# Cross attention: transposed scores from a second pass, with the maximum as one more row, in 32-row and 32-column TensorE tiles

**Profiler page.** The page is one execution under the profiler, slowest core; times in us unless marked ns, Lnnn a source line. Parts: engine busy times, 40 slices in busy tenths (PEclk is TensorE's granted clock), DMA queues, the critical chain, the costliest instruction groups (busy, mean ns, idle before and its releaser), DMA issues. The chain is left out here.

```text
span 1155.5 us, 26071 instructions
## 1 busy us (share of the span) xinstructions
PE 1025.6 (89%) x10585; PEld 705.6 (61%) x10585; DVE 690.9 (60%) x1168; ACT 518.6 (45%) x1432; POOL 365.6 (32%) x386
## 2 busy tenths in 40 slices
PE   4777999999999999999998789799959999788887
PEld 1445566666667566665666568644837777654554
DVE  3146887788777987788777621111157777563333
ACT  1246666766667666766767211111023333212221
POOL 1133355634555354644555120100032211023000
PEclk9787999999999999999999889899979999799999
DMA  2000000000000000000000020400099200219991
GB/s 69 21 10 10 16 18 13 9 18 16 18 9 14 15 18 13 14 13 16 18 5 9 9 68 1 146 1 0 1 276 279 56 1 1 69 45 286 272 237 39
DMA packets 52997, 62.00 MB, mean 54 GB/s; under 512 B 5072, under 2 KB 45456, under 8 KB 52880
## 3 DMA queue, kind: packets, MB, share of 16 engines
q1 hardware_dynamic: 51024, 56.67, 17.7%
q0 software_dynamic: 768, 2.62, 0.8%
q10 hardware_dynamic: 1088, 1.05, 0.3%
HBM read 57.97 MB, written 2.36 MB: 52 GB/s over the span
## 5 line engine op out<-in xcount | busy, mean ns | idle before, releaser
L486 PE MATMUL psum<-arena 128*128 128x128 f32 (+2 forms) x2048 | 218.9, 254 | 11.5 <-DVE arena L948 7.7
L486 PEld LDWEIGHTS psum<-arena 128*128 128x128 f32 (+2 forms) x2048 | 194.2, 159 | 52.4 <-issue 31.7
L480 PE MATMUL psum<-arena 128*128 128x512 f32 x384 | 183.6, 608 | 9.9 <-DMA arena<-in_wk 8.1
L903 DVE SCALAR_TENSOR_TENSOR arena<-psum,arena 128x1016 f32<-128x1016 f32 x144 | 180.1, 1251 | 12.5 <-ACT arena L835 11.2
L1064 POOL TENSOR_TENSOR arena<-arena 128x512 f32<-128x512 f32 x64 | 81.4, 1273 | 251.3 <-ACT arena L797 172.9
L480 PEld LDWEIGHTS psum<-arena 128*128 128x128 f32 x384 | 67.7, 192 | 70.9 <-issue 61.4
L1534 ACT ACTIVATE arena<-psum,arena 128x256 f32<-128x256 f32 x128 | 53.7, 470 | 98.5 <-DVE arena L1477 98.5
L1421 PEld LDWEIGHTS psum<-arena 128*128 128x128 f32 x512 | 67.6, 193 | 29.5 <-issue 28.5
L805 ACT ACTIVATE arena<-psum 128x128 f32<-128x128 f32 x256 | 66.7, 275 | 22.4 <-PE psum L576 22.0
L499 PEld LDWEIGHTS psum<-arena 32*32 32x32 f16 x4096 | 35.0, 89 | 68.0 <-issue 61.0
L1393 PE MATMUL psum<-arena 128*128 128x512 f32 x128 | 67.9, 615 | 8.4 <-POOL arena L1380 8.4
(11 more groups left out here) (219 smaller groups left out, 1797.6 us busy)
## 6 DMA issues: line engine op xcount, KB each, us to landing
arena<-in_e_gate SPq DMA_DIRECT2D x16, 768.0 KB, 15.3
arena<-in_e_up SPq DMA_DIRECT2D x16, 768.0 KB, 16.4
arena<-in_e_down SPq DMA_DIRECT2D x16, 768.0 KB, 16.9
arena<-in_x SPq DMA_DIRECT2D x2, 1024.0 KB, 8.7
arena<-in_wk SPq DMA_DIRECT2D x16, 128.0 KB, 2.2
arena<-in_wq SPq DMA_DIRECT2D x16, 128.0 KB, 2.2
arena<-in_wv SPq DMA_DIRECT2D x16, 128.0 KB, 2.3
arena<-in_wo SPq DMA_DIRECT2D x1, 2048.0 KB, 8.3
```

What stands on the lines that cost most here:

```text
L480: last = nc.tensor.matmul(cols(dst, n), w[:, k, :], hT[:, k, n * HALF:(n + 1) * HALF], start=(k == 0), stop=(k == KD - 1))
L486: last = nc.tensor.matmul(dst[:, b, :], lhs(b), rhs(b), start=True, stop=True)
L903: nc.vector.scalar_tensor_tensor(conv[:, :, shift:], src[:, :, :P - shift], taps[:, 3 - shift:4 - shift], conv[:, :, shift:], ALU.mult, AL ...
```

**Old kernel.**

| what | us |
|---|---|
| median of 3 runs (1152.3 to 1157.51) | 1153.16 |
| profiled execution, its own time | 1157.42 |
| its span in the trace | 1155.5 |
| busy: TensorE matmuls / VectorE / ScalarE / GpSimd | 1025.6 / 690.9 / 518.6 / 365.6 |
| cross attention: first statistics on VectorE, at | 838.92 |
| first score matmul, at | 851.70 |
| first statistics of the expert section, at | 998.34 |
| window 887 to 905: TensorE / VectorE / ScalarE / GpSimd busy of 18.00 | 18.00 / 12.81 / 6.87 / 4.53 |

**Reference program.**

```python
def xattn(q, k, v, gamma):              # B, Dq, Lq = 8, 128, 256;  8 heads of 16 rows
    qh = q.reshape(B, 8, 16, 256); kh = k.reshape(B, 8, 16, 256); vh = v.reshape(B, 8, 16, 256)
    qk = einsum('bhdq,bhdl->bhql', qh, kh) * 16 ** -0.5
    sm = softmax(qk, axis=-1)
    return gamma * einsum('bhql,bhdl->bhdq', sm, vh).reshape(B, 128, 256)
...
x = x + xattn(layernorm(x), ctx, ctx, gamma)
```

**Modification.** The scores are computed twice. A first pass gives them with the queries on partitions, only for the maxima; it has one matmul per head, on the tile of 32 rows that holds two heads, with the other head's rows of the queries zeroed (`own`). The negated maxima are written to `nm`, transposed on TensorE, and added to the queries (`qa`) in a row of the other head; in that row the keys (`ca`) are set to one and the other head's other rows to anything that meets a zero. A second pass gives the scores with the keys on partitions and the maximum already subtracted. ScalarE takes the exponentials of 128x1024 at once, straight to the operand of the value matmul, so weights are no longer transposed or copied. The values have 32 output columns per tile; a second set of value matmuls with ones gives the sums, and the result comes out in the layout of `x1`.

```diff
-            def scores(b, par, un):
-                j, q = un // 2, un % 2
-                nc.tensor.matmul(bank(un % 2), yb[par][:, q * P:(q + 1) * P],
-                                 cm[par][:, 2 * j:2 * j + 2, :].rearrange("p o l -> p (o l)"),
-                                 start=True, stop=True).then_inc(s_done, 1)
...
+            def scores(b, u):
+                qh, cp = u // 2, u % 2
+                pe.wait_ge(y_made, 2 * b + 2)
+                need(pe, max_made, 4 * b + u - 1)
+                for slot, par in ((0, 1), (1, 0)):
+                    for i in range(2):
+                        r = slice((2 * cp + i) * C, (2 * cp + i + 1) * C)
+                        last = nc.tensor.matmul(bank(2 * (u % 2) + i)[:, slot * D:(slot + 1) * D], yq[par][b % 2][r, qh * P:(qh + 1) * P],
+                                                cb[r, b, :], start=True, stop=True, tile_position=((2 * cp + i) * C, 0))
+                last.then_inc(s_done, 1)
...
-            def transposes(b, un):
...
+            def scores_T(b, par, cp):
+                pe.wait_ge(qa_made, 2 * b + par + 1)
+                pe.wait_ge(ca_made, 2 * b + par + 1)
+                need(pe, exp_made, 4 * b + 2 * par + cp)
+                for l in range(2):
+                    for i in range(2):
+                        r = slice((2 * cp + i) * C, (2 * cp + i + 1) * C)
+                        last = nc.tensor.matmul(bank(4 + i)[:, l * D:(l + 1) * D], ca[par][b % 2][r, l * P:(l + 1) * P], qa[par][r, :],
+                                                start=True, stop=True, tile_position=((2 * cp + i) * C, 0))
+                last.then_inc(sT_done, 1)
+
+            def values(b, par, part):
+                pe.wait_ge(exp_made, 4 * b + 2 * par + 2)
+                for l in range(2):
+                    for c in range(NC):
+                        lhs = ones[par] if part else vT[par][b % 2][:, l, c * C:(c + 1) * C]
+                        last = nc.tensor.matmul(val[c * C:(c + 1) * C, part * D:(part + 1) * D], lhs, pT[par][:, c, l, :],
+                                                start=(part == 0 and par == 0 and l == 0), stop=(part == 1 and par == 1 and l == 1),
+                                                tile_position=(0, c * C))
...
+            for b in range(B):
+                more = b + 1 < B
+                scores_T(b, 0, 0)
+                if more:
+                    scores(b + 1, 0)
+                scores_T(b, 0, 1)
+                if more:
+                    scores(b + 1, 1)
+                    ctx_T(b + 1)
+                scores_T(b, 1, 0)
+                if more:
+                    scores(b + 1, 2)
+                values(b, 0, 0)
+                values(b, 0, 1)
+                scores_T(b, 1, 1)
+                if more:
+                    scores(b + 1, 3)
+                values(b, 1, 0)
+                if more:
+                    maxima_T(b + 1)
+                values(b, 1, 1)
...
+        def _(act):
+            def weights(b, par, cp):
+                act.wait_ge(sT_done, 4 * b + 2 * par + cp + 1)
+                nc.scalar.activation(pT[par][:, 2 * cp:2 * cp + 2].rearrange("p c l q -> p (c l q)"), pair(4), ACT.Exp).then_inc(exp_made, 1)
...
+            def maxima(b, u):
+                nc.vector.tensor_reduce(nm[:, qh, 2 * cp * C:2 * (cp + 1) * C].rearrange("p (j s) -> p j s", s=XD)[:, :, 0],
+                                        pair(2 * (u % 2)).rearrange("p (j l) -> p j l", j=4), AX_X, ALU.max,
+                                        negate=True).then_inc(max_made, 1)
...
+            def queries(b):
+                dve.wait_ge(mT_done, b + 1)
+                for par in range(2):
+                    nc.vector.scalar_tensor_tensor(qa[par], mT_ps, aug[:, par:par + 1], yq[par][b % 2], ALU.mult, ALU.add).then_inc(qa_made, 1)
...
+                nc.vector.reciprocal(rec, val[:, D:2 * D]).then_inc(div_step, 1)
+                nc.vector.scalar_tensor_tensor(num, val[:, 0:D], gam, rec, ALU.mult, ALU.mult).then_inc(div_step, 1)
+                nc.vector.tensor_tensor(x1[:, b, :], x1[:, b, :], num, ALU.add).then_inc(x2_made, 1)
```

More of the change, by code:

```diff
@@ L50 @@
 for _name, _n in (("ident", P), ("incl", P), ("strict", P), ("ylevel", (LOGQ - 1) * QB), ("identc", QB), ("level0", QB),
-                  ("diag", P), ("ones", P), ("iota", E), ("before", P), ("headmask", XH),
+                  ("diag", P), ("ones", P), ("iota", E), ("before", P), ("own", 2), ("aug", 2), ("keep", 2),
                   ("ranks", C), ("token", B), ("quarter", GRP)):
@@ L86, in constant_table @@
     put("quarter", r // C == np.arange(GRP)[None, :])
-    put("headmask", r // XD == np.arange(XH)[None, :])
+    two = np.arange(2)[None, :]
+    put("own", (r // XD) % 2 == two)
+    put("aug", r % C == XD * (1 - two))
+    put("keep", r % C != XD * (1 - two))
     return t
@@ L1293, in build_cross, with const, pair @@
     consts, x1, mhalf = fixed["consts"], fixed["x1"], fixed["mhalf"]
[L1294 to L1297, removed]
+    def const(name):
+        return consts[:, CONST[name][0]:CONST[name][1]]
+    ident, own, aug, keep = const("ident"), const("own"), const("aug"), const("keep")
+    NC = P // C
     stats, mv = room.take(B, 6), room.take(B, 2)
-    r1, r2, r3 = room.take(B), room.take(B), room.take(B)
+    r1, r2, r3 = room.take(B), room.take(B), room.take(2, B)
     gam = room.take(1)
-    yb = [room.take(D) for _ in range(2)]
     cb = fixed["ctx"]
[L1303 to L1309, removed]
+    yq = [[room.take(D) for _ in range(2)] for _ in range(2)]
+    ca = [[room.take(D) for _ in range(2)] for _ in range(2)]
+    qa = [room.take(D) for _ in range(2)]
+    nm = room.take(2, P)
+    vT = [[room.take(2, P) for _ in range(2)] for _ in range(2)]
+    ones = [room.take(C) for _ in range(2)]
+    pT = [room.take(NC, 2, D) for _ in range(2)]
+    rec, num = room.take(D), room.take(D)
     def bank(i):
         return ps[:, i * HALF:(i + 1) * HALF]
[L1315 to L1318, removed]
+    def pair(i):
+        return ps[:, i * HALF:(i + 2) * HALF]
+    mT_ps, cT_ps = bank(6)[:, 0:D], bank(6)[:, D:2 * D]
+    val = bank(7)
     with ExitStack() as ctx:
@@ L1322, in sem @@
             return ctx.enter_context(nc.semaphore(name))
[L1324 to L1328, removed]
+        stat_step, stat_made, r_step, r_made = sem("xstat_step"), sem("xstat_made"), sem("xr_step"), sem("xr_made")
+        gam_in, cb_in, fixed_made = sem("gam_in"), [sem("ctx_first_in"), sem("ctx_rest_in")], sem("xfixed_made")
+        y_made, ca_made, qa_made, vT_made = sem("y_made"), sem("ca_made"), sem("qa_made"), sem("vT_made")
+        s_done, max_made, mT_done, cT_done = sem("score_done"), sem("max_made"), sem("mT_done"), sem("cT_done")
+        sT_done, exp_made, half_done, val_done = sem("scoreT_done"), sem("xexp_made"), sem("val_half_done"), sem("val_done")
+        div_step, x2_made = sem("div_step"), sem("x2_made")
         block = ctx.enter_context(nc.Block())
         def ctx_in(b):
[L1333 to L1343, removed]
+            return cb_in[0] if b < 2 else cb_in[1]
         @block.sync
@@ L1357, in _ @@
         def _(pool):
+            nc.gpsimd.memset(nm, 0.0).then_inc(fixed_made, 1)
             for par in range(2):
-                nc.gpsimd.memset(cT[par][:, :, :, XD:XD + 1], 1.0).then_inc(ones_made, 1)
+                nc.gpsimd.memset(ones[par], 0.0).then_inc(fixed_made, 1)
+                for i in range(2):
+                    nc.gpsimd.memset(vT[par][i], 0.0).then_inc(fixed_made, 1)
+            pool.wait_ge(fixed_made, 7)
+            for par in range(2):
+                nc.gpsimd.memset(ones[par][:, par * XD:(par + 1) * XD], 1.0).then_inc(fixed_made, 1)
             pool.wait_ge(stat_made, B)
@@ L1364, in _ @@
             pool.wait_ge(r_step, 2)
[L1366 to L1374, removed]
-                pool.wait_ge(ctx_in(b), 16)
[L1376 to L1386, removed]
+            for par in range(2):
+                nc.gpsimd.tensor_scalar(r3[:, par, :], r2, XD ** -0.5, own[:, par:par + 1], ALU.mult, ALU.mult).then_inc(r_made, 1)
+            pool.wait_ge(r_made, 2)
+            for b in range(B):
+                need(pool, qa_made, 2 * b - 2)
+                for par in range(2):
+                    nc.gpsimd.tensor_scalar(yq[par][b % 2], x1[:, b, :], mv[:, b, 0:1], r3[:, par, b:b + 1],
+                                            ALU.subtract, ALU.mult).then_inc(y_made, 1)
+                pool.wait_ge(ctx_in(b), 16)
+                need(pool, sT_done, 4 * b - 4)
+                for par in range(2):
+                    nc.gpsimd.tensor_scalar(ca[par][b % 2], cb[:, b, :], keep[:, par:par + 1], aug[:, par:par + 1],
+                                            ALU.mult, ALU.add).then_inc(ca_made, 1)
@@ L1388, in _ @@
         @block.tensor
         def _(pe):
-            def scores(b, par, un):
-                j, q = un // 2, un % 2
-                need(pe, exp_made, NU * b + un - 1)
```

(175 more changed lines are left out.)

**Outcome.** The edit saved 2.4% of the run time.

The kernel takes 1126.39 us (median of 4 runs, 1126.14 to 1130.62) against 1155.34 us for the kernel before (4 runs): a ratio of 0.976, 95% interval 0.9723 to 0.9797. The profiled execution took 1130.62 us, with a span of 1128.8 us, 26.7 us less than the span before. Nearly all of it is in the cross attention: from its first statistics to those of the experts it took 998.34 - 838.92 = 159.4 us and now takes 971.41 - 838.34 = 133.1 us.

The account below looks back on a forecast made before the run. The prediction took TensorE to bound the cross attention: 2 us less for each of eight sequences, 16 us, plus 4 us at the ends, gave 1153 - 20 = 1133 us, with 1107 to 1152 us in 8 of 10 cases.

Parts of the forecast that it names:

- TensorE bounds the stretch: Cross attention: TensorE works without a gap, about 17.5 us a sequence with transposes, while VectorE and ScalarE wait for it.
- a floor near 10 us: Transposed scores: one pair of banks forces four rounds of matmuls, exponential and signalling, about 2.4 us each per sequence.
- Overlap two deep: Cross attention matmuls: only neighbouring ones overlap, so 128 instructions take about 15.2 us instead of 30.5 us a sequence.
- a mild sign: Earlier profile row, 4096 small-tile matmuls of 173 ns in 47.5 us together, read as only mild evidence of tile overlap.
- The ends: First and last sequences: masked copies gone, no last scores to interleave, extra slow-clock score pass; 4 us net in favour.
- the prediction's 16: Cross attention: 15.5 us a sequence, 2 us less, over eight sequences, saves 16 us.
- The other side: Cross attention: tiles do not overlap, a sequence takes about 31 us, kernel near 1261 us; slower was given 0.16.
- Overlap four deep: Cross attention: banks and exponentials would bind at about 12 us a sequence, kernel some 1107 us; no separate chance given.

**Why the prediction was right, and where its terms were off.**

**The main cause.** The kernel became 29 us faster (1155.3 to 1126.4 us) because a sequence of the cross attention takes 13.1 us in place of some 17.5, and it does so because the new matmuls sit on 32-row and 32-column tiles of TensorE that run beside each other. The packing decides: with the same instructions on one column tile instead of four the kernel took 1215.8 us, and with one row tile in place of two in each group it took 1273.5 us (most of that from a lower clock; at full speed its sequences would take an estimated 17.6 to 18.3 us), both slower than before the change. The saved transposes are real, 3.4 us of TensorE a sequence, and the packed values give 2.6 us. But the transposes could go only because the scores are computed twice, and packed that costs no more than 1.0 us.

**TensorE bounds the stretch: right.** After the change it is busy for 12.50 of the 13.12 us of a sequence, and waits twice, 0.61 us together, for the exponentials. VectorE (8.4 us) and ScalarE (4.6 us) stay lighter. The single pair of banks for the transposed scores, taken for a floor near 10 us, held TensorE for 0.35 us of that.

**Overlap two deep: wrong, and this is the step that failed.** The prediction let the second instruction of a float32 matmul wait for the first and only neighbouring matmuls overlap, 15.2 us for the 128 instructions and 15.5 us a sequence. The first half holds: on one tile, instructions do wait for each other (32 in 7.02 us, 0.22 us each). The second does not: four column tiles ran side by side, 32 instructions in 1.87 us. The row that the prediction read as a mild sign said more: 4096 small-tile matmuls of 173 ns in 47.5 us are, by their durations, about 15 in flight at once, where the full-array ones (224 of 396 ns in 53.3 us) are 1.7. When the order in the program was changed so that all matmuls of one tile stood together, 16 of them still took 1.10 us and the kernel 1129.2 us; four start within 0.05 us, so later matmuls start ahead of earlier ones that wait for their own tile. The page "TensorE: Matmul & The Clock Gate" of the Trainium skill (Part 3, The mechanism) says that matmuls start and end strictly in the order of the program; that run disagrees, and the measurement decides. The Trainium skill's page "TensorEngine Tiling (Array Packing)", section Theoretical Speedup, gives up to 4 times for one dimension of at most 32; the trace agrees, with 7.02 / 1.87 = 3.75 for the columns. The score matmuls stayed two deep because each group uses two row tiles, not because of a rule of float32: at the start, where two groups on four row tiles were ready together, 16 instructions took 2.20 us and eight on two tiles 1.92 us, both at a clock of 0.50. In the loop each group of transposed scores is followed by first-pass scores on the same two row tiles; an order that puts different row tiles next to each other was not tried.

**The ends: wrong in sign.** The prediction booked 4 us in favour: the masked copies leave the start, the last sequence has no scores to interleave, and the first pass at a slow clock takes some back. The copies did leave: the first scores came 8.59 us after the section's first statistics, where they had come after 12.78. But four units of scores, their maxima, two transposes and the queries now run one after the other before the first transposed scores, so the start went from 12.78 to 17.77 us. The first sequence took 20.00 us, because TensorE's granted clock stayed at 0.50 for most of it. The last, with nothing to interleave, took 16.58 us (954.83 to 971.41), TensorE waiting for exponentials and again at a clock near 0.50 for some 3.5 us. When full-array matmuls on constants filled the gaps of the start, the clock was 1.00, the first sequence took 13.12 us, and the kernel 1119.5 us: the slow clock had cost 6.9 us.

**The sum.** From the first scores (after: transposed scores) to the experts, the kernel before took 146.6 us. After: 20.0 + 6 x 13.12 + 16.6 = 115.3 us, 31.3 us less. The start gave back 5.0 us, so the section gained 26.3 us of the span's 26.7. Eight sequences at 13.1 us in place of 17.5 would have given 35 us, 19 us more than the prediction's 16 (8 x 2.4); the ends took back about 8.7 us where it had booked 4 in favour. That 1133 us came within 7 us of the measured time is in part luck: two errors of 19 and some 13 us went against each other.

**The rivals.** The other side was to come from tiles that do not overlap, at about 1261 us. That mechanism is real: with the values on one column tile the change loses 63 us against the kernel before. The packed tiles of this kernel simply do overlap. Overlap four deep was given about 12 us a sequence and 1107 us; the columns were four deep and the rows two, at 13.1 us a sequence, and the ends made the rest of the difference.

**Left open.** Why the clock stayed low in the kernel with one row tile (0.50 to 0.62 in each sequence, TensorE never idle in the full ones after the first) was not taken further; its 1273.5 us hold the loss of overlap and the loss of clock together, and only the first, by the estimate 17.6 to 18.3 us of full speed a sequence, belongs to the question. Nor do the runs say whether the gaps of the start or its narrow tiles kept the clock low in the first sequence; it was at 0.50 already in the gaps, and did not rise in 6.70 us of row-tile work without one (856.10 to 862.80).

**What to carry to other kernels.**

A float32 matmul instruction on one 32-column tile costs by itself about as much as a full-array one (0.22 us against 0.238, both streaming 256 columns); it pays when two to four tiles have work at the same time, so count the tiles that are ready together between two waits, not the matmuls. Order in the program within such a group hardly matters (0.25 us a sequence here), but the waits do, since they decide how many tiles can be in flight. Look at the granted clock of the stretch where a new scheme starts: the one that opened here with gaps and narrow tiles ran at half speed, and filling the gaps with full-array work gave back 6.9 us.

**What the runs showed of the hardware.**

- Matmuls on different tiles overtake each other: 16 instructions, four in a row for each of four column tiles, took 1.10 us, and 1.07 us with the tiles in turn; on one tile they took 3.64 us.
- TensorE can be busy without a pause and still be granted half its speed (0.50, the level of 1.2 GHz): with the scores on one row tile at a time it was busy for 35.20 of 35.20 us at 0.50. In the kernel after, it was busy with row tiles for 6.69 of the 6.70 us from 856.10 to 862.80 at 0.50; the first value matmuls began at 867.45, and the clock rose to 1.00 between 871 and 874. Full-array matmuls ahead of the scores kept it at 1.00.
- VectorE's reciprocal of 128x256 out of PSUM took 1.76 us, where a multiplication of that shape out of PSUM (`scalar_tensor_tensor`) took 0.49 us; TensorE waited for neither within a sequence.
- GpSimd's `tensor_scalar` over 128x256 with two per-partition operands took 1.22 us for subtract and multiply, and 0.56 us for multiply and add.
